# Another order of slots in the fused last attention and output phase of a two-layer adaLN kernel, with a sum tile of its own for the last element

## The chip, the cores and the metric

One core of one Trainium2 chip runs the whole program. The metric is the device time of one execution in microseconds, the median of the runs.

## The reference

Sixteen elements (sequences) of 512 rows and 256 columns go through two layers. Each layer is a residual attention block and a residual feed-forward block, each behind a layer norm with a scale and shift of its own per element and each with a gate. Layer 0 has causal softmax attention and a GELU feed-forward of composed weights. Layer 1, the part that matters here, is:

```
h = _layernorm(x) * (1 + ca) + sa
q, k, v = split(h @ w_attn);  q = elu(q) + 1;  k = elu(k) + 1
y_t = (q_t . sum_{s<=t} k_s v_s) / (q_t . sum_{s<=t} k_s + 1e-6)     # 16 heads of 16
x = x + ga * (y @ w_proj)
h = _layernorm(x) * (1 + cb) + sb
x = x + gb * (h @ (W + lilora)^T + b)
```

Everything is fp32. The matrix products are made as three products of a high and a low part (`PASSES`).

## The kernel before, in words

The program is a chain of phases: setup, softmax attention, weight composition and feed-forward of layer 0, and then `tail_phase`, which holds all of layer 1. Only the last is touched. In it nothing waits for a whole phase: one loop runs over the elements b, and one body of it works on four elements at a time, b+1 (its q, k, v), b (its attention), b-1 (end of its attention) and b-2 (the final product). Bodies -1 to 3 and 14 to 17 are written out, bodies 4 to 13 are a hardware loop.

The 16 heads of an element are four groups g. For each, TensorE makes the diagonal blocks of the scores ("scores", L1181, into the PSUM tiles `st`). ScalarE copies two of the four tiles to `pT` (L982) and GpSimd masks them (L956), VectorE copies and masks the other two (L1092). Then TensorE multiplies with v ("values", L1207, tile `pv`) and adds what earlier chunks contribute (L1216, `before`), from the chunk sums `sums` that VectorE makes (L1103) out of the state products "kv" (L1192). ScalarE copies `pv` out (`oT`, L987), TensorE transposes it ("nrm", L1224), VectorE divides (L1144 to L1152, `on`). "aT" transposes the result (L1276), ScalarE and VectorE split it in high and low (L1030, L1157), "o" is the output projection (L1285), VectorE gates it (L1165), GpSimd adds it to x into the tile `x2` (`add`, L938).

The second norm reads `x2`: statistics and aggregates on VectorE (L193, L202 to L205), 1/sigma on GpSimd (L209, L211), `normalise` on ScalarE (L223), transposes "hT2" (L229), modulation into fp32 and high part on ScalarE (L236, L242), low part on VectorE (L249). "out" is the final product: a bias row (L1265) and 12 matmuls a half (L1270), gated by VectorE (L1119), added to `x2` by GpSimd (`add2`, L943) and stored. The first norm, for element b+2, takes the same steps through "hT", with both parts of its split on VectorE (L255, L257). "qk" parts 0 to 3 are the q and k projections (L1237), each followed by an exponential on ScalarE (L999), a feature step on VectorE (L1126, L1135) and for k by two masked copies on ScalarE (`km`, L1008). "v" is the v projection (L1251, copied at L1024) and "kn" transposes k (L1244, copied at L1014).

The order is written by hand. A body has 30 slots, and every entry of `PLAN` is (slot, what, part, offset of the element, PSUM bank):

```
PLAN = [(0, "scores", 0, 0, None), (1, "nrm", 3, -1, 0), (1, "qk", 2, 0, 1), (2, "kv", 0, 0, 2), (3, "hT2", 0, -2, 0),
...
for at, what, part, off, bank in PLAN:
    for step, later in steps.get(what, ()):
        bb = b + off - (at + later) // SLOTS
```

TensorE follows the list in its order. The other engines go through the slots, and `ACT_STEPS`, `DVE_STEPS` and `POOL_STEPS` say how many slots behind the entry a step of theirs comes. Each engine executes in order, and waits on semaphores say when it may. All transposes and projections share three PSUM tiles `gen`, banks 0 to 2; `bank_free` (L865) waits until the entry that last used the bank has been read. On SP's queue a body issues the load of x for b+2 (L182), the residual and the gate for b-1 (L904, L907) and the store of b-2 (L892).

## Time and profile before

| | us |
|---|---|
| runs: median (lowest, highest) of 3 | 2124.82 (2123.64, 2127.17) |
| profiled execution: its own time | 2128.23 |
| its span | 2126.5 |
| busy over the span: PE, DVE, ACT, POOL | 1886.9, 1404.7, 1066.2, 539.0 |

The span runs from the first to the last instruction of the profile; 1.7 us of the execution's time lie around it. The first scores of the last phase begin at 1477.2, so the last 649 us are its element loop. PE is TensorE's matmuls, DVE VectorE, ACT ScalarE, POOL GpSimd. A busy share is a mean over phases with different limits.

### The profile page before, as it was taken

To read this page: it belongs to the slowest core of one execution; us is meant where nothing else is said; L and a number is where in the kernel's file an instruction comes from. 1 tells how busy PE (TensorE), PEld (TensorE's weight loads), DVE (VectorE), ACT (ScalarE), POOL (GpSimd) and SP (SyncE) were. 2 spreads that over 40 slices of the span, in tenths; PEclk is the share of its full clock that TensorE was granted. 3 is DMA by queue.
4 is the path that set the end of the run, shared out by engine and by line. 5 is a ranking of instruction groups with operands and counts; after the bars stand their busy time and mean duration, and the time that the engine had idled before them with its cause. 6 is when DMAs were issued, how large, how long until landed. Compare 5 with 4: busy or idle time off the path is not lost. (4 is left out here: it accounts for less than half of the span.)

```text
span 2126.5 us, 50311 instructions
## 1 busy us (share of the span) xinstructions
PE 1886.9 (89%) x16538; PEld 1526.7 (72%) x16538; DVE 1404.7 (66%) x4197; ACT 1066.2 (50%) x2001; POOL 539.0 (25%) x802
## 2 busy tenths in 40 slices
PE   5799999999999999949799999996988988988985
PEld 4567667676766676637789999994777777777774
DVE  4678778787877787725456666664666666666662
ACT  1366566566656665524433333333565565655642
POOL 2322222222322232210001111212223323233232
PEclk9899999999999999979999999997999999999996
DMA  2444444444444444249721111101211101001000
GB/s 101 86 86 97 92 93 96 89 96 93 96 89 94 93 96 84 54 102 200 179 78 40 58 41 39 39 31 38 86 34 56 42 32 64 32 32 64 23 34 33
DMA packets 76532, 154.87 MB, mean 73 GB/s; under 512 B 18829, under 2 KB 30566, under 8 KB 76134
## 3 DMA queue, kind: packets, MB, share of 16 engines
q1 hardware_dynamic: 74342, 152.63, 29.8%
q8 instruction: 67, 1.10, 0.2%
q10 hardware_dynamic: 2048, 0.53, 0.1%
q14 instruction: 75, 0.61, 0.1%
HBM read 77.00 MB, written 25.23 MB: 48 GB/s over the span
## 5 line engine op out<-in xcount | busy, mean ns | idle before, releaser
L582 DVE CUSTOM_DVE_ANT_0 soft_nat<-soft_nat,soft_neg_mask 128x512 f32<-128x512 f32 (+3 forms) x1024 | 478.9, 516 | 145.5 <-PE soft_nat L655 131.4
L509 ACT ACTIVATE soft_pT<-soft_st 128x512 f32<-128x512 f32 x640 | 375.2, 598 | 322.5 <-PE soft_st L670 320.6
L487 POOL TENSOR_SCALAR_AFFINE_SELECT soft_pT<-soft_pT 128x256 f32<-128x256 f32 (+1 forms) x384 | 177.2, 483 | 614.1 <-ACT soft_pT L509 574.6
L670 PE MATMUL soft_st<-soft_pack 97*128 97x512 f32 (+3 forms) x1024 | 291.8, 347 | 27.5 <-DMA soft_pack<-soft_mrow 25.3
L655 PE MATMUL soft_nat<-soft_pack 96*128 96x512 f32 (+3 forms) x1024 | 283.2, 338 | 14.2 <-DVE soft_mcol L582 7.6
L655 PEld LDWEIGHTS soft_nat<-soft_pack 96*128 96x128 f32 x1024 | 176.6, 194 | 60.3 <-issue 27.3
L670 PEld LDWEIGHTS soft_st<-soft_pack 97*128 97x128 f32 x1024 | 167.0, 192 | 51.5 <-DMA soft_pack<-soft_mrow 44.8
L1684 ACT ACTIVATE ffn_g<-ffn_up 128x512 f32<-128x512 f32 x128 | 76.7, 599 | 221.8 <-PE ffn_up L1731 220.9
L684 PE MATMUL soft_pv<-soft_pT,soft_vaug 128*32 128x512 f32 (+3 forms) x2048 | 167.8, 446 | 1.5 <-ACT soft_oT L524 1.5
L956 POOL TENSOR_SCALAR_AFFINE_SELECT lin_pT<-lin_pT 128x512 f32<-128x512 f32 x128 | 78.6, 635 | 304.8 <-ACT lin_pT L982 304.8
L1744 PE MATMUL ffn_down<-ffn_w_hi,ffn_g_lo 128*128 128x256 f32 x512 | 144.9, 283 | 0.0
L1744 PE MATMUL ffn_down<-ffn_w_lo,ffn_g_hi 128*128 128x256 f32 x512 | 144.8, 283 | 0.0
L582 DVE DVE_READ_ACCUMULATOR2_ANT soft_mcol<- 128x1 f32 x1024 | 144.4, 141 | 0.0
L1744 PE MATMUL ffn_down<-ffn_w_hi,ffn_g_hi 128*128 128x256 f32 x512 | 144.3, 282 | 0.0
L1092 DVE TENSOR_TENSOR lin_pT<-lin_st,lin_tri 128x512 f32<-128x512 f32 x128 | 82.3, 685 | 75.1 <-PE lin_st L1181 75.1
L684 PEld LDWEIGHTS soft_pv<-soft_pT,soft_vaug 128*32 128x32 f32 x2048 | 54.4, 110 | 103.8 <-issue 99.9
L1708 DVE CAST ffn_g_hi<-ffn_g 128x512 fp32r<-128x512 f32 x128 | 58.3, 456 | 103.8 <-ACT ffn_g L1684 103.8
L209 POOL TENSOR_TENSOR ffn_ln_rstd<-ffn_ln_veps,top_minus_half 128x4 f32<-128x4 f32 x16 | 18.5, 1155 | 377.1 <-DVE ffn_ln_veps L205 377.1
L1710 DVE TENSOR_TENSOR ffn_g_lo<-ffn_g,ffn_g_hi 128x512 fp32r<-128x512 f32 x128 | 103.3, 807 | 4.4
L1744 PEld LDWEIGHTS ffn_down<-ffn_w_hi,ffn_g_hi 128*128 128x128 f32 x512 | 97.6, 191 | 5.3
L1744 PEld LDWEIGHTS ffn_down<-ffn_w_lo,ffn_g_hi 128*128 128x128 f32 x512 | 97.6, 191 | 5.0
L1744 PEld LDWEIGHTS ffn_down<-ffn_w_hi,ffn_g_lo 128*128 128x128 f32 x512 | 97.6, 191 | 0.0
(230 smaller groups left out, 4311.3 us busy)
## 6 DMA issues: line engine op xcount, KB each, us to landing
soft_pack<-soft_split SPq DMA_DIRECT2D x768, 64.0 KB, 2.4
soft_ln_x<-in_x SPq DMA_DIRECT2D x16, 512.0 KB, 3.6
soft_xres<-in_x SPq DMA_DIRECT2D x16, 512.0 KB, 3.9
x_after<-soft_xres SPq DMA_DIRECT2D x16, 512.0 KB, 2.7
comp_raw<-in_b SPq DMA_DIRECT2D x32, 256.0 KB, 5.2
comp_raw<-in_a SPq DMA_DIRECT2D x32, 256.0 KB, 5.0
ffn_x<-x_after SPq DMA_DIRECT2D x16, 512.0 KB, 4.0
x_after<-ffn_x SPq DMA_DIRECT2D x16, 512.0 KB, 2.9
```

The lines of the kernel that those rows point to most:

```text
L487: e.affine_select(out=part, in_=part, pattern=[[0, part.shape[1]], [1, P]], compare_op=ALU.is_ge, fill=0.0, base=0, channel_multiplier=-1) ...
L509: e.activation(dst, bank[:], ACT.Exp, scale=float(HD) ** -0.5).then_inc(s[f"exp{i}_done"], 1)
L582: mm = e.tensor_tensor_reduce(bank[:, at:at + keys], bank[:, at:at + keys], neg_mask[:, S - keys:S], 1.0, LOWEST, ALU.add, ALU.max, cols[: ...
L655: mm = e.matmul(bank[:, at:at + keys], pack[0:MAX_ROW, 0, hd, P * t:P * t + P], pack[0:MAX_ROW, 1, hd, 0:keys], start=(i == 0), stop=True, ...
L670: mm = e.matmul(bank[:, at:at + S - P * t], pack[0:rows, 1, hd, P * t:P * t + P], pack[0:rows, 0, hd, P * t:S], start=True, stop=True, ski ...
L684: mm = e.matmul(pv[32 * hd:32 * hd + 32, P * j:S], vaug[par][:, j, 4 * G + hd, :], pT[G % 2][:, sl, at:at + S - P * j], start=(j == 0), st ...
L956: e.affine_select(out=rows, in_=rows, pattern=[[0, T], [1, P]], compare_op=ALU.is_ge, fill=0.0, base=0, channel_multiplier=-1).then_inc(s[ ...
L1092: e.tensor_tensor(pT[part % 2][:, i, :].rearrange("p (t x) -> p t x", t=T), st[i][:].rearrange("p (t x) -> p t x", t=T), tri[:].rearrange( ...
L1684: e.activation(g32[:, j % 2, :], up[j % 2][:], ACT.Gelu_apprx_tanh).then_inc(s["gelu_done"], 1)
L1708: e.tensor_copy(g[0][:, j % RING, :], g32[:, j % 2, :]).then_inc(s["g_hi_done"], 1)
L1710: e.tensor_tensor(g[1][:, j % RING, :], g32[:, j % 2, :], g[0][:, j % RING, :].bitcast(F32), ALU.subtract).then_inc(s["g_lo_done"], 1)
L1744: mm = e.matmul(bank[:, t % 2 * D:(t % 2 + 1) * D], g[z][:, j % RING, t * P:(t + 1) * P], w2[a][:, j, :], start=(i == 0 and j == 0 and t % ...
```

## The change

`PLAN` has the same entries in another order. "kv 0" keeps its place, but VectorE makes its sums ahead of the feature step. "aT" comes ahead of "hT2", and "hT2" behind "aT 1" and in bank 2. The output projections lie ahead of and behind value group 1. The final product of b-2 moves from slots 11 and 12 to 17 and 19, into the stretch of score group 2, with "kv 1" between its halves. "v 0" stays in bank 0 but moves to slot 28, ahead of the last values in the list, so that its copy falls into the next body. The statistics of both norms, the first norm's normalisations and GpSimd's sums move to later slots, and the second norm's normalisations move to the body after. `x2` has a second tile, which only the last element uses, and `add` of that element has no wait for `add2` of the one before.

```diff
@@ -157,11 +157,11 @@
 class Norm:
 
 
-    def __init__(self, m, x_in, consts, scale, shift, copies, name="ln", x=None):
+    def __init__(self, m, x_in, consts, scale, shift, copies, name="ln", rows_of=None):
         self.x_in, self.k, self.scale, self.shift = x_in, consts, scale, shift
         self.stream = x_in if isinstance(x_in, Stream) else None
-        self.loads = self.stream is None and x is None
-        self.x = self.stream.x if self.stream else m.sb(f"{name}_x", [P, T, D]) if self.loads else x
+        self.loads, self.rows_of = self.stream is None and rows_of is None, rows_of
+        self.x = self.stream.x if self.stream else m.sb(f"{name}_x", [P, T, D]) if self.loads else None
         self.stats = m.sb(f"{name}_stats", [P, T, 6])
         self.mv = m.sb(f"{name}_mv", [P, T, 2])
         self.veps = m.sb(f"{name}_veps", [P, T])
@@ -811,10 +813,15 @@
     b_hi = m.sb("b_hi", [P, D], F32R)
     bias_rows = m.sb("bias_rows", [P, 2, D], F32R)
     pick = m.sb("pick", [P, P], F32R)
-    x2 = m.sb("x2", [P, T, D])
+    x2 = m.sb("x2", [P, 2, T, D])
     gated2 = m.sb("gated2", [P, T, D])
     gate2 = m.sb("gate2", [P, n, D])
-    norm2 = Norm(m, None, consts, *mods2, copies=1, name="ln2", x=x2)
+
+    def sum_of(b):
+
+        return x2[:, 1 if isinstance(b, int) and b == n - 1 else 0]
+
+    norm2 = Norm(m, None, consts, *mods2, copies=1, name="ln2", rows_of=sum_of)
     h2 = norm2.h[0]
 
     st = [m.ps(f"st{i}") for i in range(4)]
@@ -829,18 +836,18 @@
     s = {name: m.sem(name) for name in names.split()}
 
     SLOTS = 30
-    PLAN = [(0, "scores", 0, 0, None), (1, "nrm", 3, -1, 0), (1, "qk", 2, 0, 1), (2, "kv", 0, 0, 2), (3, "hT2", 0, -2, 0),
-            (4, "values", 0, 0, None), (5, "hT2", 1, -2, 1), (5, "qk", 3, 0, 2), (6, "aT", 0, -1, 0), (6, "aT", 1, -1, 1),
-            (7, "scores", 1, 0, None), (8, "nrm", 0, 0, 2), (9, "o", 0, -1, 0), (10, "hT", 0, 1, 1), (11, "hT", 1, 1, 2),
-            (11, "out", 0, -2, 0), (12, "out", 1, -2, 1), (13, "values", 1, 0, None), (14, "o", 1, -1, 2),
-            (15, "scores", 2, 0, None), (16, "kn", 1, 0, 0), (16, "nrm", 1, 0, 1), (17, "qk", 0, 1, 2), (18, "kv", 1, 0, 0),
-            (20, "values", 2, 0, None), (23, "scores", 3, 0, None), (24, "nrm", 2, 0, 1), (24, "qk", 1, 1, 2),
-            (25, "v", 0, 1, 0), (27, "values", 3, 0, None), (28, "v", 1, 1, 1), (29, "kn", 0, 1, 2)]
-    STATISTICS = (0, 4, 5, 6)
-    STATISTICS2 = (18, 18, 20, 20)
-
-    ACT_STEPS = {"scores": (("copy", 1),), "values": (("oT", 2),), "hT": (("hT", 1),), "hT2": (("hT2", 1),), "v": (("v", 2),),
-                 "aT": (("aT", 1),), "kn": (("kn", 1),), "qk": (("ex", 1), ("km", 4))}
+    PLAN = [(0, "scores", 0, 0, None), (1, "nrm", 3, -1, 0), (2, "qk", 2, 0, 1), (2, "kv", 0, 0, 2), (3, "aT", 0, -1, 0),
+            (4, "values", 0, 0, None), (6, "aT", 1, -1, 1), (6, "hT2", 0, -2, 2), (7, "qk", 3, 0, 0), (8, "scores", 1, 0, None),
+            (9, "nrm", 0, 0, 1), (9, "hT2", 1, -2, 2), (10, "o", 0, -1, 0), (11, "values", 1, 0, None), (13, "hT", 0, 1, 1),
+            (13, "hT", 1, 1, 2), (14, "o", 1, -1, 0), (15, "scores", 2, 0, None), (16, "kn", 1, 0, 1), (17, "nrm", 1, 0, 2),
+            (17, "out", 0, -2, 0), (18, "kv", 1, 0, 1), (19, "out", 1, -2, 2), (20, "values", 2, 0, None), (22, "qk", 0, 1, 0),
+            (23, "scores", 3, 0, None), (24, "nrm", 2, 0, 1), (25, "qk", 1, 1, 2), (28, "v", 0, 1, 0),
+            (27, "values", 3, 0, None), (28, "v", 1, 1, 1), (29, "kn", 0, 1, 2)]
+    STATISTICS = (10, 11, 12, 13)
+    STATISTICS2 = (22, 22, 25, 25)
+
+    ACT_STEPS = {"scores": (("copy", 1),), "values": (("oT", 2),), "hT": (("hT", 1),), "hT2": (("hT2", 1),),
+                 "v": (("v", 2),), "aT": (("aT", 1),), "kn": (("kn", 1),), "qk": (("ex", 1), ("km", 4))}
     DVE_STEPS = {"scores": (("copy", 1),), "kv": (("sums", 1),), "hT": (("hT", 2),), "hT2": (("lo2", 3),), "nrm": (("nrm", 1),),
                  "aT": (("aT", 2),), "o": (("o", 2),), "out": (("out", 2),), "qk": (("feat", 2),)}
     POOL_STEPS = {"scores": (("mask", 2),)}
@@ -934,19 +941,20 @@
 
                 rows = slice(2 * i, 2 * i + 2)
                 e.wait_ge(s["gated_done"], 2 * b + i + 1)
-                since(e, s["y_done"], 2 * (b - 1) + i + 1)
-                e.tensor_tensor(x2[:, rows, :], xres[:, rows, :], gated[:, rows, :], ALU.add).then_inc(s["x_done"], 1)
+                if not isinstance(b, int) or b < n - 1:
+                    since(e, s["y_done"], 2 * (b - 1) + i + 1)
+                e.tensor_tensor(sum_of(b)[:, rows, :], xres[:, rows, :], gated[:, rows, :], ALU.add).then_inc(s["x_done"], 1)
 
             def add2(b, i):
                 rows = slice(2 * i, 2 * i + 2)
                 e.wait_ge(s["gated2_done"], 2 * b + i + 1)
-                e.tensor_tensor(gated2[:, rows, :], gated2[:, rows, :], x2[:, rows, :], ALU.add).then_inc(s["y_done"], 1)
+                e.tensor_tensor(gated2[:, rows, :], gated2[:, rows, :], sum_of(b)[:, rows, :], ALU.add).then_inc(s["y_done"], 1)
 
             def body(b):
                 for slot_ in range(SLOTS):
-                    if slot_ == 11 and valid(b + 2, n):
+                    if slot_ == 15 and valid(b + 2, n):
                         norm.rsqrt(e, b + 2)
-                    if slot_ == 22 and valid(b - 1, n):
+                    if slot_ == 27 and valid(b - 1, n):
                         norm2.rsqrt(e, b - 1)
                     for step, g, bb, _ in due(POOL_STEPS, b, slot_):
                         for i in range(2):
@@ -955,10 +963,10 @@
                             e.sem_inc(s["masking"], 1)
                             e.affine_select(out=rows, in_=rows, pattern=[[0, T], [1, P]], compare_op=ALU.is_ge, fill=0.0,
                                             base=0, channel_multiplier=-1).then_inc(s["masked"], 1)
-                    if slot_ in (14, 16) and valid(b - 2, n):
-                        add2(b - 2, (slot_ - 14) // 2)
-                    if slot_ in (15, 18) and valid(b - 1, n):
-                        i = (slot_ - 15) // 3
+                    if slot_ in (20, 22) and valid(b - 2, n):
+                        add2(b - 2, (slot_ - 20) // 2)
+                    if slot_ in (21, 23) and valid(b - 1, n):
+                        i = (slot_ - 21) // 2
                         if i == 0:
                             e.wait_ge(s["xres_loaded"], 16 * b)
                         add(b - 1, i)
@@ -969,10 +977,10 @@
         def _(e):
             def body(b):
                 for slot_ in range(SLOTS):
-                    if slot_ in (13, 14, 15, 16) and valid(b + 2, n):
-                        norm.normalise(e, b + 2, slot_ - 13)
-                    if slot_ in (23, 24, 25, 26) and valid(b - 1, n):
-                        norm2.normalise(e, b - 1, slot_ - 23)
+                    if slot_ in (18, 19, 20, 21) and valid(b + 2, n):
+                        norm.normalise(e, b + 2, slot_ - 18)
+                    if slot_ in (2, 3, 4, 5) and valid(b - 2, n):
+                        norm2.normalise(e, b - 2, slot_ - 2)
                     for step, part, bb, bank in due(ACT_STEPS, b, slot_):
                         if step == "copy":
@@ -1072,14 +1080,14 @@
                     if valid(b + 2, n):
                         if slot_ in STATISTICS:
                             norm.statistics(e, b + 2, STATISTICS.index(slot_))
-                        if slot_ == 10:
+                        if slot_ == 14:
                             norm.variance(e, b + 2)
                     if valid(b - 1, n):
                         for t in range(T):
                             if slot_ == STATISTICS2[t]:
                                 e.wait_ge(s["x_done"], 2 * (b - 1) + t // 2 + 1)
                                 norm2.statistics(e, b - 1, t)
-                        if slot_ == 21:
+                        if slot_ == 26:
                             norm2.variance(e, b - 1)
                     for step, part, bb, bank in due(DVE_STEPS, b, slot_):
                         if step == "copy":
```

The rows below are the body of the hardware loop as it is issued; the names are those of the code with `lin_` ahead, and the lines of the changed kernel's last phase lie 7 or 8 higher.

TensorE, from the state products of chunk group 0 ("kv 0") to the k projection, first before and then with the change:

```order
L1192 MATMUL lin_gen<-lin_vaug,lin_kn 32x192 x4
L1192 MATMUL lin_gen<-lin_vaug,lin_kn 32x128 x4
L1192 MATMUL lin_gen<-lin_vaug,lin_kn 32x64 x4
L229 MATMUL lin_gen<-top_ident,lin_ln_n 128x128 x4
L1200 REGISTER_ALU
L1207 MATMUL lin_pv<-lin_pT,lin_vaug 32x128 x16
L1216 MATMUL lin_pv<-lin_qT,lin_sums 128x128 x3
L865 REGISTER_ALU
L229 MATMUL lin_gen<-top_ident,lin_ln_n 128x128 x4
L1237 MATMUL lin_gen<-lin_ln_h_hi,lin_w_hi 128x512 x2
```

```order
L1200 MATMUL lin_gen<-lin_vaug,lin_kn 32x192 x4
L1200 MATMUL lin_gen<-lin_vaug,lin_kn 32x128 x4
L1200 MATMUL lin_gen<-lin_vaug,lin_kn 32x64 x4
L1284 MATMUL lin_gen<-top_ident,lin_on 128x128 x4
L1208 REGISTER_ALU
L1215 MATMUL lin_pv<-lin_pT,lin_vaug 32x128 x16
L1224 MATMUL lin_pv<-lin_qT,lin_sums 128x128 x3
L872 REGISTER_ALU
L1284 MATMUL lin_gen<-top_ident,lin_on 128x128 x4
L231 MATMUL lin_gen<-top_ident,lin_ln_n 128x128 x4
L872 ISA
L1245 MATMUL lin_gen<-lin_ln_h_hi,lin_w_hi 128x512 x2
```

A set of aT transposes has taken the place of the hT2 transposes ahead of the values, and the second set and hT2 0 follow behind the sums' product.

VectorE, around the chunk sums 0, behind the divide step of group 3; before and with the change:

```order
L1126 TENSOR_SCALAR lin_low<-lin_ex 128x512
L1135 SCALAR_TENSOR_TENSOR lin_qT<-lin_gen,lin_low 128x512
L1097 ISA
L50 REGISTER_ALU
L1103 TENSOR_TENSOR lin_sums<-lin_gen,lin_own 128x768
L193 BN_STATS lin_ln_stats<-lin_ln_x 128x6 x3
L247 ISA
L249 TENSOR_TENSOR lin_ln_h_lo<-lin_ln_h,lin_ln_h_hi 128x512
L1124 REGISTER_ALU
L50 REGISTER_ALU
```

```order
L1111 TENSOR_TENSOR lin_sums<-lin_gen,lin_own 128x768
L1132 REGISTER_ALU
L1134 TENSOR_SCALAR lin_low<-lin_ex 128x512
L1143 SCALAR_TENSOR_TENSOR lin_qT<-lin_gen,lin_low 128x512
L1164 ISA
L1165 TENSOR_TENSOR lin_aT_lo<-lin_gen,lin_aT_hi 128x512
L1164 REGISTER_ALU
L1165 TENSOR_TENSOR lin_aT_lo<-lin_gen,lin_aT_hi 128x512
L249 ISA
L251 TENSOR_TENSOR lin_ln_h_lo<-lin_ln_h,lin_ln_h_hi 128x512
L1132 REGISTER_ALU
```

The sums come ahead of the feature step of q, the three statistics behind them are gone, and the aT_lo steps come ahead of the low half of the second norm and of the k feature step.

VectorE, around the chunk sums 1, behind the divide step of group 1; before and with the change:

```order
L193 BN_STATS lin_ln_stats<-lin_x 128x6 x2
L1124 REGISTER_ALU
L50 REGISTER_ALU
L1126 TENSOR_SCALAR lin_low<-lin_ex 128x512
L1135 SCALAR_TENSOR_TENSOR lin_qT<-lin_gen,lin_low 128x512
L1097 REGISTER_ALU
L1103 TENSOR_TENSOR lin_sums<-lin_gen,lin_own 128x768
L193 BN_STATS lin_ln_stats<-lin_x 128x6 x2
```

```order
L1127 TENSOR_TENSOR lin_gated<-lin_gen,lin_gate 128x512
L1105 REGISTER_ALU
L1111 TENSOR_TENSOR lin_sums<-lin_gen,lin_own 128x768
L1127 TENSOR_TENSOR lin_gated<-lin_gen,lin_gate 128x512
L195 BN_STATS lin_ln_stats<-lin_x 128x6 x2
L1132 REGISTER_ALU
L50 REGISTER_ALU
L1134 TENSOR_SCALAR lin_low<-lin_ex 128x512
L1143 SCALAR_TENSOR_TENSOR lin_qT<-lin_gen,lin_low 128x512
```

The statistics and the feature step that stood ahead of the sums stand behind them, and the gated halves of the final product stand around them.

## Rows read from the trace of the kernel before

**Rows 1.** Windows: one full body, the last element's body, what follows.

```profile
core 0: us, PE busy (x) PEld busy (x) DVE busy (x) ACT busy (x) POOL busy (x), PEclk, DMA share, GB/s
1735.66:1774.60 38.94, 34.73 (x475) 29.54 (x474) 25.47 (x62) 22.33 (x41) 12.90 (x16) 1.00 0.12 44
2046.27:2082.58 36.31, 28.60 (x427) 24.14 (x426) 19.15 (x44) 16.60 (x31) 11.19 (x14) 0.96 0.10 35
2082.58:2126.50 43.92, 22.41 (x104) 19.45 (x104) 11.09 (x25) 8.73 (x14) 8.82 (x8) 0.66 0.06 24
```

**Rows 2.** Waits of TensorE, 1478 to 2090: us in total, times, longest us.

```profile
PE lin_pv L1216 <- DVE lin_sums L1103: 30.1, 32, 1.4
PE lin_gen L1285 <- DVE lin_aT_lo L1157: 17.9, 15, 1.2
PE lin_pv L1207 <- issue: 9.5, 15, 3.2
PE lin_gen L1265 <- DVE lin_gated L1165: 7.1, 13, 0.9
```

**Rows 3.** Timeline of TensorE: start us, us, instruction, count, [idle before, ended by].

```profile
1699.80 0.86 PE L1192 MATMUL lin_gen<-lin_vaug,lin_kn 128*32 128x192 f32 x24
...
1701.18 1.08 PE L1207 MATMUL lin_pv<-lin_pT,lin_vaug 128*32 128x128 f32 x32
...
1702.75 0.94 PE L1216 MATMUL lin_pv<-lin_qT,lin_sums 128*128 128x128 f32 x6 [0.50 <-DVE lin_sums L1103]
...
1709.63 0.48 PE L1285 MATMUL lin_gen<-lin_w_hi,lin_aT_hi 128*128 128x256 f32 x2 [1.23 <-DVE lin_aT_lo L1157]
...
1712.75 0.50 PE L1265 MATMUL lin_gen<-lin_bias_rows,lin_pick 128*128 128x512 f32 x1 [0.53 <-DVE lin_gated L1165]
...
1714.52 0.40 PE L1265 MATMUL lin_gen<-lin_bias_rows,lin_pick 128*128 128x512 f32 x1
...
1726.14 0.94 PE L1216 MATMUL lin_pv<-lin_qT,lin_sums 128*128 128x128 f32 x6 [1.40 <-DVE lin_sums L1103]
1727.01 1.17 PE L1181 MATMUL lin_st<-lin_qT,lin_km 32*128 32x128 f32 x32
1728.11 0.66 PE L1224 MATMUL lin_gen<-top_ident,lin_oT 128*128 128x128 f32 x4
1728.52 0.71 PE L1237 MATMUL lin_gen<-lin_ln_h_hi,lin_w_hi 128*128 128x512 f32 x2
...
1729.98 0.40 PE L1251 MATMUL lin_gen<-lin_w_hi,lin_ln_h_hi 128*128 128x256 f32 x2
...
1732.02 1.08 PE L1207 MATMUL lin_pv<-lin_pT,lin_vaug 128*32 128x128 f32 x32 [0.45 <-issue]
```

**Rows 4.** Timeline of VectorE: chunk sums, and two feature minimums.

```profile
1701.75 0.95 DVE L1103 TENSOR_TENSOR lin_sums<-lin_gen,lin_own 128x768 f32<-128x768 f32 x1
...
1723.83 0.60 DVE L1126 TENSOR_SCALAR lin_low<-lin_ex 128x512 f32<-128x512 f32 x1 [0.15 <-ACT lin_ex L999]
...
1732.02 0.43 DVE L1126 TENSOR_SCALAR lin_low<-lin_ex 128x512 f32<-128x512 f32 x1 [1.58 <-ACT lin_ex L999]
```

**Rows 5.** Timelines of ScalarE and GpSimd in the same body.

```profile
1711.92 1.45 ACT L236 ACTIVATE lin_ln_h<-lin_gen,top_mods 128x512 f32<-128x512 f32 x2 [1.85 <-PE lin_gen L229]
...
1728.95 1.09 ACT L223 ACTIVATE lin_ln_n<-lin_x,lin_ln_nmr,lin_ln_rstd 128x256 f32<-128x256 f32 x2 [1.24 <-POOL lin_ln_nmr L211]
1729.95 1.06 ACT L982 ACTIVATE lin_pT<-lin_st 128x512 f32<-128x512 f32 x2
...
1722.86 1.29 POOL L938 TENSOR_TENSOR lin_x<-lin_xres,lin_gated 128x512 f32<-128x512 f32 x1
```

**Rows 6.** Timeline at the end of the phase: TensorE, VectorE, GpSimd.

```profile
2079.09 1.13 PE L1207 MATMUL lin_pv<-lin_pT,lin_vaug 128*32 128x128 f32 x32 [3.24 <-issue]
...
2102.49 0.69 DVE L1165 TENSOR_TENSOR lin_gated<-lin_gen,lin_gate 128x512 f32<-128x512 f32 x1 [0.75 <-PE lin_gen L1285]
...
2103.31 1.26 POOL L938 TENSOR_TENSOR lin_x<-lin_xres,lin_gated 128x512 f32<-128x512 f32 x1
```

More of the change, by code:

```diff
@@ L184, in rows @@
     def rows(self, b, t):
-        return self.x[:, ds(b, 1), t, :].rearrange("p o d -> p (o d)") if self.stream else self.x[:, t, :]
+        if self.stream:
+            return self.x[:, ds(b, 1), t, :].rearrange("p o d -> p (o d)")
+        return self.x[:, t, :] if self.loads else self.rows_of(b)[:, t, :]
     def statistics(self, e, b, t):
```

## The prediction

> **What bounds the kernel now.** The change touches only the last phase, so I first cut that phase at its score groups, with the windows view. One body of the element loop lasts 38.94 us, of which TensorE works 34.73, VectorE 25.47, ScalarE 22.33 and GpSimd 12.90, all at a granted clock of 1.00, the full 2.4 GHz [rows 1]. No engine but TensorE is near the body's length, so what a body can lose is TensorE's 4.21 us of idle. The second view is the list of waits of TensorE over the phase: the chunk sums of VectorE 30.1 us, the low half of the transposed attention output (aT_lo) 17.9, an "issue" wait ahead of a value group 9.5, and the gated product ahead of the bias row 7.1 [rows 2]. The third view is TensorE's timeline of one body; it shows each of these at its place: 0.50 us before the first chunk-sum product, 1.23 before the first output projection, 0.53 before the bias row, 1.40 before the second chunk-sum product, 0.45 before the last value group [rows 3]. Their sum is 4.11, so nearly all of the 4.21 has a name. Full bodies are those of elements 2 to 14, thirteen; eight of them lie between 1735.66 (element 7) and 2046.27 (element 15), 38.83 us each. Elements 0 and 1 have fewer parts, and the last element and the bodies behind it have their own stretches of 36.31 and 43.92 us [rows 1].
>
> **What becomes of each wait.** I walk the new body, from the first score group at 0. From one start to the next TensorE takes 1.10 us for scores, 0.41 for four transposes, and 1.46 for a q or k projection [rows 3]; everything else is read in the same way.
>
> *Chunk sums 0.* Before, VectorE multiplied the sums behind the q feature step and began at 1701.75, 1.95 after the state products began at 1699.80 [rows 3, 4]. Now the sums stand ahead of that step, and VectorE waits for the products alone: 0.86 for them, 0.07 to be seen, 0.95 for the sums, 1.88 altogether. TensorE does more in that time: 1.38 for the state products and a set of transposes, and 1.0 for the values (1.08 with their drain), 2.4 in all. The 0.50 goes. The transposes put there (aT 0) need the normalised rows of group 3, ready 3.4 after the body's start, and TensorE comes to them at 3.9: free.
>
> *Output projection.* Its 1.23 us waited for aT_lo, which stood on VectorE behind a k feature step. Now the two aT steps are made early, one ahead of value group 0, and the first projection comes after score group 1. It no longer waits for aT_lo but for its PSUM bank 0, which the k feature step must have read. That step stands on VectorE behind the low half of the second norm (hT2 0). I take this as a new wait. From the end of the hT2 transposes: 1.45 of ScalarE for two modulations, 0.69 for the low half (the gated product, of the same size, stands for it), 0.43 for the minimum and 0.69 for the rest of the feature step, and four hand-overs of 0.1: 3.7. TensorE covers it with a projection (1.5), scores (1.1) and eight transposes (0.8), 3.4. So 0.3 is left [rows 3 to 6]; with one activation ahead of the modulations it could be 0.8, with overlaps 0. I take 0.35.
>
> *Bias row.* Before, one output projection stood directly ahead of the final product, whose bank it shared. Now a score group and two sets of transposes (1.9 together) stand between them, against 0.07 + 0.69 for the gated product; VectorE also has the two splits of the next h ahead of it (a 0.43 and a 0.69 each, 2.2) and ends almost as TensorE arrives. 0 to 0.3; I take 0.1 in place of 0.53.
>
> *Chunk sums 1.* The state products now lie between the two halves of the final product: 1.77 + 1.0 of TensorE work stand between them and the sums' product, against 1.0 for the sums. The statistics of the second norm have left the stretch ahead of the sums. The 1.40 goes.
>
> *Last value group.* ScalarE began its two score copies 2.94 after the scores began, because two normalisations that waited 1.24 for GpSimd stood ahead; they ended at 1731.01, and the masks let TensorE go on at 1732.02, 1.0 later [rows 3, 5]. The normalisations are moved to the next body. The copies then begin some 1.3 after the scores, the masks end at 3.4, and TensorE arrives at 4.5. The 0.45 goes.
>
> So 4.11 becomes 0.45 and the body 35.3 us by this count. Counted from start to start the waits are larger, since the drain of the pipeline ahead of each is lost as well; all starts added up in the new order give 34.0 without a wait and 34.6 with the two. I take 35.0, 3.9 less than now. 13 x 3.9 = **50.7 us**.
>
> **What is moved at no cost.** The norm's four statistics, its four normalisations and the GpSimd sums go to other slots. VectorE's 25.5 and ScalarE's 22.3 of 35 leave room [rows 1]. The thinnest cover is at the seam of two bodies: k feature step, two masked copies of k, oT 3, the v copies (now after the seam), kn, scores, all serial. By my walk v 1 is copied 0.2 us before the bank is wanted by q 2. If 0.2 is lost there, each body pays what is beyond it. The load of x for element b+2 keeps its place on SP's queue behind the store of b-2; its first reader is now 12 us into the body, no longer at the body's start, so it stays hidden. The store is triggered later by some 8 us and its buffer is needed a body later.
>
> **First and last bodies.** Elements 0 and 1 have little work to put into the gaps; I allow them a quarter and a half of 3.9, 3.0 together. The last element's body takes 36.31 to the normalising transposes at 2082.58; the 3.24 us wait ahead of its last values [rows 6] shrinks to 1.9 (3.4 for the masks less 1.5 of work), and the four other waits go as in a full body, 3.7 with what they leave, and 0.5 of pipeline drain: 5.5 less. The very last bodies get longer. Both output projections now precede the final product there and share bank 0 with it: one more gated product (0.69, with hand-overs 0.85) on the path, 0.5 for the second hT2 set, which waits for the bank of the first. GpSimd's add of the last element (1.28) still stands behind the add2 of the one before, which comes 1.3 later. Before, the last add began at 2103.31, right behind the last projection's gated product at 2102.49 [rows 6]. Together 2.6 more. **The own sum tile** is worth 0: it drops a wait for add2, and GpSimd executes that add2 ahead of the add anyway. Sum of this part: 3.0 + 5.5 - 2.6 = **5.9 us**.
>
> **Sum.** 56.6 us off the profiled execution's 2128.23 gives 2071.6. The median of the runs is 2124.82, 3.4 lower; from it the forecast is **2068 us**. A measurement of this kernel can tell about 0.2%, or 4 us, from no change.
>
> **A row that speaks against it.** The minimum of a feature step took 0.60 us at 1723.83, and 0.43 at 1732.02. In the first case GpSimd was adding, from 1722.86 for 1.29 us [rows 4, 5]. So it lost 0.17 beside an add. The change moves the four adds to the stretch before the q feature step of the next element. By my walk the last add ends 0.4 before that step begins, so I count nothing; bounded by the rows it is 0 to 0.17, or up to 1.28 if the step were held for a whole add. The Trainium skill ("SBUF — State Buffer", "Who interferes with whom") says that VectorE in its two-port modes and GpSimd take one shared port pair in turn, and the one that comes second is blocked for the whole instruction. The 0.17 here agrees with a block that was nearly over. By that rule an add that slips by half a microsecond would hold the step for the rest of the add, not for 0.17.
>
> **Rivals.**
> *B, the seam gives part back* (0.15). The add slips over the feature step, or the seam's 0.2 us is not there; the serial run k feature, masked k, oT, v copies then holds q 2 or the first scores. Speaks for it: almost everything at the seam is serial and the row above. Against: the same run took as long before and TensorE did not wait in it. Price: up to 1.28 less the 0.2, so 1.1 per body, 14 us: 2082.
> *C, slower than before* (0.04). The second norm's normalisations now feed hT2 in the body after, and TensorE, in order, stands still at hT2 0 with the k projection, scores 1 and the output projection behind it. They need 1/sigma from GpSimd, which follows the later adds, the masks and the aggregates. In my walk it is ready 4 us before ScalarE wants it. Each microsecond beyond those 4 costs one per body; from 8.4 us late on, the whole gain is lost, and at 9 the time is 2068 + 13 x 5 = 2133. Against it: now 4.8 us pass from the end of an add (1724.15) to the first normalisation at 1728.95 [rows 5]; in the new order some 10 lie between the last add and that place.
> *D, it does not do what it says* (0.03): TensorE's new waits are as long as the old, because copies and masks of a score group (3.4 us from the scores' start) are met by less work somewhere. Against it: every value group has 3.0 us or more of work ahead of it by count. 2121 to 2129.
>
> **How the numbers follow.** The forecast has 0.78. Its own range: body of 34.0 (no wait at all) gives 13 us less than 35.0, of which I allow 10: 2058. A body of 35.8 gives 10 more: 2078. To reach 8 in 10 with B I go to 2084. Faster by over 0.2%: 0.78 + 0.15 = 0.93; within 0.2%: 0.03; slower: 0.04.
>
> **What would show it.** Right: bodies of 34.6 to 35.4 us; no wait for chunk sums in TensorE's list (30.1 us now); the wait for aT_lo gone, a wait of 0.2 to 0.5 per body for the k feature step ahead of the first projection; the wait ahead of the last values gone; from 2082.58's counterpart to the end about 46.5 us, not 43.9. Wrong: a wait of TensorE at hT2 (C), at oT 3, q 2 or the first scores (B), a feature minimum of over 0.6 us (B), or a body above 36.

## The result, and the profile of the changed kernel

| | before | changed |
|---|---|---|
| median (range; runs) in one measurement, us | 2125.99 (2123.64 to 2135.15; 4) | 2060.98 (2057.11 to 2063.32; 4) |
| profiled execution, us | 2128.23 | 2060.87 |
| its span, us | 2126.5 | 2059.1 |

The ratio is 0.9685, with a 95% interval of 0.9652 to 0.9717: 3.15% faster. The forecast was 2068 us in a range of 2058 to 2084.

The windows of the changed kernel, cut as in [rows 1] (full body of element 8, the last element's body up to the normalising transposes of its group 3, what follows); columns as there:

```profile
1738.71:1773.80 35.09, 34.66 (x473) 29.59 (x472) 25.11 (x62) 22.28 (x41) 13.45 (x16) 1.00 0.14 49
1984.04:2014.20 30.16, 27.68 (x427) 23.47 (x426) 19.25 (x44) 16.40 (x32) 11.20 (x14) 1.00 0.13 41
2014.20:2059.10 44.90, 19.50 (x104) 16.67 (x104) 11.25 (x25) 10.95 (x18) 8.71 (x8) 0.68 0.06 24
```

TensorE works 34.66 us in a body, as before (34.73); its idle time fell from 4.21 to 0.43. Its list of waits from 1470 us to the end (us in total, times, longest us):

```profile
PE lin_gen L231 <- ACT lin_ln_n L225: 9.8, 2, 9.3
...
PE lin_gen L1273 <- DVE lin_gated L1173: 3.2, 12, 0.8
...
PE lin_gen L1293 <- DVE lin_kT L1143: 2.4, 11, 0.3
...
PE lin_pv L1224 <- DVE lin_sums L1111: 1.1, 3, 0.6
```

The sums' 30.1 us in 32 waits [rows 2] are 1.1 in 3, the low half of aT and the "issue" wait ahead of the values are gone from the full bodies. What is left of a body's waits stands in TensorE's timeline (start, us, instruction, count, [idle before, ended by]):

```profile
1749.78 0.50 PE L1293 MATMUL lin_gen<-lin_w_hi,lin_aT_hi 128*128 128x256 f32 x2 [0.22 <-DVE lin_kT L1143]
...
1757.90 0.50 PE L1273 MATMUL lin_gen<-lin_bias_rows,lin_pick 128*128 128x512 f32 x1 [0.21 <-DVE lin_gated L1173]
```

These are the two waits that the prediction kept, at 0.22 (forecast 0.35) and 0.21 (forecast 0.1).

For the waits that went, the same body shows by how much each operand is early. VectorE, GpSimd and TensorE:

```profile
1746.28 0.69 DVE L1165 TENSOR_TENSOR lin_aT_lo<-lin_gen,lin_aT_hi 128x512 fp32r<-128x512 f32 x1 [0.78 <-ACT lin_aT_hi L1038]
1760.68 0.96 DVE L1111 TENSOR_TENSOR lin_sums<-lin_gen,lin_own 128x768 f32<-128x768 f32 x1
...
1767.74 1.23 POOL L964 TENSOR_SCALAR_AFFINE_SELECT lin_pT<-lin_pT 128x512 f32<-128x512 f32 x2 [1.52 <-ACT lin_pT L990]
...
1763.41 0.94 PE L1224 MATMUL lin_pv<-lin_qT,lin_sums 128*128 128x128 f32 x6
...
1770.17 1.08 PE L1215 MATMUL lin_pv<-lin_pT,lin_vaug 128*32 128x128 f32 x32
```

The low half of aT is done at 1746.97, 2.8 us before the first projection; the sums of chunk 1 at 1761.64, 1.8 before their product; the masks ahead of the last values at 1768.97, 1.2 before them. The sums of chunk 0 are done 0.4 before theirs.

**Where the time went.** For both profiled executions the last phase is cut at its first transposes (1452.74 and 1447.71), the first scores of elements 0, 2 and 15, and the end:

| stretch, us | before | changed | difference | forecast |
|---|---|---|---|---|
| phases ahead | 1452.74 | 1447.71 | -5.0 | 0 |
| first transposes to first scores | 24.51 | 20.03 | -4.5 | 0 |
| elements 0 and 1 | 64.47 | 60.61 | -3.9 | -3.0 |
| elements 2 to 14 | 504.55 | 455.69 | -48.9 | -50.7 |
| element 15 and what follows | 80.23 | 75.06 | -5.2 | -2.9 |

The first line is not the change: its code is the same, and in the 14 profiles of all kernels here the phase began anywhere from 1444.30 to 1454.41 us. That scatter is why the experiments below are read by stretches of the trace, which repeat (elements 2 to 14 took 455.69 us here and 455.71 in a second profile of the same kernel), and by medians only beside them. "The phase" is from its first transposes to the end: 673.8 us before, 611.4 changed.

### The profile page after: what moved, and what is told of

The parts are those of the page before. It is cut to its first block and busy times, and to the rows that moved or that the text cites. A ratio compares the mean times of both kernels' runs of the same rounds, so it can differ in the third digit from the quotient of the medians.

```text
span 2059.1 us, 50300 instructions
## 1 busy us (share of the span) xinstructions
PE 1874.0 (91%) x16538; PEld 1517.0 (74%) x16538; DVE 1397.3 (68%) x4197; ACT 1065.8 (52%) x2001; POOL 545.4 (26%) x802
```

## The experiments

The theory under test is the prediction's: each of TensorE's waits went for the reason that the walk gave, and what is left hangs on VectorE's order. The rivals are that something else made the gain (the own tile, the start of the phase), or that a removed wait only comes back elsewhere. Of the waits that went, only that for the sums of chunk 0 is put back by an experiment; for the other three, which together are larger, the reason rests on the rows above.

### One sum tile

```diff
-    x2 = m.sb("x2", [P, 2, T, D])
+    x2 = m.sb("x2", [P, 1, T, D])
-        return x2[:, 1 if isinstance(b, int) and b == n - 1 else 0]
+        return x2[:, 0]
-                if not isinstance(b, int) or b < n - 1:
-                    since(e, s["y_done"], 2 * (b - 1) + i + 1)
+                since(e, s["y_done"], 2 * (b - 1) + i + 1)
```

> The changed kernel with a single sum tile again, so that the sums of the last element wait for the second adds of the one before. The main theory (the order of the slots alone makes the gain; GpSimd's own order puts those second adds ahead in any case) expects the same time, within 3 us of the changed kernel, about 2061, and the same 9.3 us wait of the last element's norm transposes. The rival, that the own tile for the last element carries a part of the gain, expects the end stretch (44.9 us from the third score group's norm transposes of the last element) to grow by over 1 us.

Bodies 35.12 us, from element 15's scores to the end 74.95 us (75.06), the phase 611.3 (611.4). The median, 2066.85 us (2054.78 to 2076.44), lies outside the 3 us expected; its profile puts 3.6 us of that in the phases ahead. The own tile is worth nothing.

### The sums behind the feature step again

```diff
-(1, "nrm", 3, -1, 0), (2, "qk", 2, 0, 1), (2, "kv", 0, 0, 2)
+(1, "nrm", 3, -1, 0), (1, "qk", 2, 0, 1), (2, "kv", 0, 0, 2)
```

> The changed kernel with one step put back: the projection of q 2 in slot 1 again, so that VectorE takes its feature step before the chunk sums of 0. The main theory (the waits for the sums went because VectorE took them before the feature step) expects the values of score group 0 to wait .4 to .8 us for the sums in each of the 14 full bodies again, bodies of 35.5 to 35.9 us in place of 35.1, and 6 to 11 us in all, about 2069. The rival (the waits went because the other moves left VectorE idle there, and this one does nothing) expects bodies of 35.1 and the time of the changed kernel.

TensorE's timeline of this kernel, at the first chunk-sum product:

```profile
1715.66 0.94 PE L1224 MATMUL lin_pv<-lin_qT,lin_sums 128*128 128x128 f32 x6 [0.50 <-DVE lin_sums L1111]
```

Bodies 35.62, elements 2 to 14 6.6 us longer, the phase 7.0; median 2066.53. The wait is the order of VectorE's two steps, as the walk had it.

### The same step alone, in the kernel before

```diff
-(1, "nrm", 3, -1, 0), (1, "qk", 2, 0, 1), (2, "kv", 0, 0, 2)
+(1, "nrm", 3, -1, 0), (2, "qk", 2, 0, 1), (2, "kv", 0, 0, 2)
```

> The kernel before with this one step alone: the projection of q 2 in slot 2, its feature step behind the chunk sums of 0. If the walk of the prediction holds, the .50 us wait for the sums goes from each full body, 38.9 becomes 38.4, and 13 of them with the parts of the first bodies give 6 to 8 us, 2118 to 2120. The rival says that the wait is only passed on, since the feature step of q 2 and with it the second score group come .4 us later: bodies of 38.9 still, 2125.

Neither held: 38.75 us in place of 38.94, so 0.19 of the 0.50. TensorE and VectorE in one body of it:

```profile
1735.49 0.94 PE L1216 MATMUL lin_pv<-lin_qT,lin_sums 128*128 128x128 f32 x6
1736.59 0.66 PE L229 MATMUL lin_gen<-top_ident,lin_ln_n 128*128 128x128 f32 x4 [0.16 <-DVE lin_qT L1135]
```

```profile
1734.12 0.96 DVE L1103 TENSOR_TENSOR lin_sums<-lin_gen,lin_own 128x768 f32<-128x768 f32 x1 [0.74 <-PE lin_gen L1192]
1735.00 0.42 DVE L193 BATCH_NORM_STATS2 lin_ln_stats<-lin_ln_x 128x6 f32<-128x256 f32 x1
1735.33 0.41 DVE L1126 TENSOR_SCALAR lin_low<-lin_ex 128x512 f32<-128x512 f32 x1
1735.85 0.69 DVE L1135 SCALAR_TENSOR_TENSOR lin_qT<-lin_gen,lin_low 128x512 f32<-128x512 f32 x1
```

TensorE no longer waits for the sums; but the hT2 transposes behind them use the bank that the feature step of q must have read, and that step is now the later one. In the changed kernel a set of transposes in that same bank stands at the same place, and it does not wait:

```profile
1744.21 0.69 DVE L1143 SCALAR_TENSOR_TENSOR lin_qT<-lin_gen,lin_low 128x512 f32<-128x512 f32 x1
...
1744.96 0.66 PE L1284 MATMUL lin_gen<-top_ident,lin_on 128*128 128x128 f32 x4
```

The transposes begin 0.78 us after the sums' product, against 1.10 above. What differs ahead of them is the statistic at 1735.00: it stands between the sums and the feature step and delays the latter by 0.33, and the change moves it away. Without it the feature step would have ended at 1736.21, just before TensorE came; that is arithmetic on the rows, not a run. The waits do not come off one at a time. The median is 2119.52 (ratio 0.9996, 0.9975 to 1.0017): not to be told from no change.

### The last element's sum first

```diff
+                    last = isinstance(b, int) and b == n
+                    if last and slot_ in (20, 22):
+                        if slot_ == 20:
+                            e.wait_ge(s["xres_loaded"], 16 * b)
+                        add(b - 1, (slot_ - 20) // 2)
+                    if last and slot_ == 27:
+                        add2(b - 2, 0)
+                        add2(b - 2, 1)
```

VectorE's statistics and variance move with them, to slots 17 and 18 of that body.

> The changed kernel, and in the last body alone GpSimd makes the sums of the last element ahead of both second adds of the one before, into the tile of their own, with VectorE's statistics right behind them. The main theory (the 9.27 us wait of the last norm transposes is the chain sum, statistics, 1/sigma, normalisation, started late because of GpSimd's order) expects that wait to shrink to 1 to 3 us and the time to fall by 6 to 8 us, to about 2054. The rival (the last element's sum waits for its own gated product, not for the order) expects the wait to stay above 7 us and the time within 2 us of the changed kernel.

In the changed kernel, and then in this one, TensorE waits for the last element's normalised rows as follows:

```profile
2040.03 1.09 PE L231 MATMUL lin_gen<-top_ident,lin_ln_n 128*128 128x128 f32 x4 [9.27 <-ACT lin_ln_n L225]
```

```profile
2039.37 0.63 PE L231 MATMUL lin_gen<-top_ident,lin_ln_n 128*128 128x128 f32 x4 [1.27 <-ACT lin_ln_n L225]
```

The stretch from element 15's scores to the end is 68.28 us in place of 75.06: the main theory's size. So the tile alone does nothing, and the tile with the order on GpSimd and VectorE that it permits is worth 6.8 us, give or take the 1.1 by which two profiles of the changed kernel differ in this stretch (below). The median, 2059.11 (ratio 0.9698, 0.9669 to 0.9726), is not to be told from the changed kernel's, and the 2054 expected was not reached.

### Two attempts at the waits that are left

First, the k projection ahead of hT2 0:

```diff
-(6, "aT", 1, -1, 1), (6, "hT2", 0, -2, 2), (7, "qk", 3, 0, 0)
+(6, "aT", 1, -1, 1), (7, "qk", 3, 0, 0), (7, "hT2", 0, -2, 2)
```

> The changed kernel with the projection of k 3 issued ahead of the last layer's transposes 0 in slots 6 to 7, so that VectorE's feature step of k 3 comes earlier. The main theory (the wait of .22 us of output projection 0 is for that feature step, through the buffer they share) expects that wait to go or shrink to under .1, bodies of 34.8 to 35.0 in place of 35.11, 2 to 5 us in all. The rival (VectorE is behind there for other work, or the later transposes make a wait of their own for their bank) expects bodies of 35.1 or longer.

Second, the gated product of projection 1 ahead of the splits of the next h:

```diff
-"hT": (("hT", 2),)
+"hT": (("hT", 3),)
-"o": (("o", 2),)
+"o": (("o", 1),)
```

> The changed kernel with the gated product of output projection 1 ahead of the splits of the next element's transposes on VectorE in slot 15. The main theory (the bias matmul's wait of .21 us is for that gated product, which stands behind the splits) expects the wait to go and bodies of 34.8 to 35.0 in place of 35.11, 2 to 5 us in all. The rival (the splits come later in turn, and the q projection or VectorE's mask work waits for them) expects 35.1 or longer.

Both took their wait away and made the body longer: 35.65 and 35.47 us (medians 2070.62 and 2070.14). TensorE of the first, then TensorE and VectorE of the second:

```profile
1728.62 0.50 PE L1293 MATMUL lin_gen<-lin_w_hi,lin_aT_hi 128*128 128x256 f32 x2 [0.26 <-DVE lin_gated L1173]
```

```profile
1731.24 0.48 PE L1273 MATMUL lin_gen<-lin_bias_rows,lin_pick 128*128 128x512 f32 x1
...
1734.74 0.50 PE L1273 MATMUL lin_gen<-lin_bias_rows,lin_pick 128*128 128x512 f32 x1 [0.79 <-DVE lin_on L1160]
```

```profile
1730.57 0.69 DVE L259 TENSOR_TENSOR lin_ln_h_lo<-lin_ln_h,lin_ln_h_hi 128x512 fp32r<-128x512 f32 x1
1731.18 0.42 DVE L257 CAST lin_ln_h_hi<-lin_ln_h 128x512 fp32r<-128x512 f32 x1
1731.64 1.02 DVE L259 TENSOR_TENSOR lin_ln_h_lo<-lin_ln_h,lin_ln_h_hi 128x512 fp32r<-128x512 f32 x1
1732.58 1.28 DVE L1100 TENSOR_TENSOR lin_pT<-lin_st,lin_tri 128x512 f32<-128x512 f32 x2
...
1734.26 0.42 DVE L1160 TENSOR_TENSOR lin_on<-lin_gen,lin_rec 128x256 f32<-128x256 f32 x1
```

VectorE is busy 72% of a body, yet from a gated product to the next divide step it has no gap. What is put ahead there pushes back the step behind, and TensorE waits for that one, through the bank it reads. The rival held in both.

Part of the loss is of another kind. In each, a low-half subtraction of VectorE, 0.69 elsewhere, runs beside one of GpSimd's masks: 1.02 in the second (above, at 1731.64), 1.12 in the first. GpSimd in the second, VectorE in the first:

```profile
1731.48 1.67 POOL L964 TENSOR_SCALAR_AFFINE_SELECT lin_pT<-lin_pT 128x512 f32<-128x512 f32 x2 [1.22 <-ACT lin_pT L990]
```

```profile
1724.76 1.12 DVE L251 TENSOR_TENSOR lin_ln_h_lo<-lin_ln_h,lin_ln_h_hi 128x512 fp32r<-128x512 f32 x1
```

So 0.33 of the 0.79 us wait is that, and the 0.43 lost in the first is more than its new wait of 0.26. How the orders would do without it was not run.

### Two moves of the change taken back

The second normalisation in the body of its sums, and q 0 of the next element in bank 2:

```diff
-                    if slot_ in (2, 3, 4, 5) and valid(b - 2, n):
-                        norm2.normalise(e, b - 2, slot_ - 2)
+                    if slot_ in (25, 26, 27, 28) and valid(b - 1, n):
+                        norm2.normalise(e, b - 1, slot_ - 25)
```

> The changed kernel with the second normalisation on ScalarE back in the body of its sums, in slots 25 to 28, instead of slots 2 to 5 of the next. The main theory (GpSimd's sums end at 1766.2, .3 us ahead of VectorE's statistics tail and about 7 us ahead of the body's end, and 1/sigma follows only then, so that ScalarE must stand ahead of the exponentials of the next k projection) expects ScalarE to wait 2 us or more there, the seam to wait with it, and bodies of 36.5 to 38.5, 20 to 45 us more in all. The rival (ScalarE has room at the seam) expects bodies within .2 us of 35.1.

```diff
-(22, "qk", 0, 1, 0)
+(22, "qk", 0, 1, 2)
```

> The changed kernel with the projection of the next q in bank 2, the bank of the k projection behind it, as in the kernel before. The main theory (the 4.5 us that the start of the phase lost, from the first transposes to the first scores, were the k projection's wait for VectorE's feature step of q in the same bank) expects the stretch from the first transposes to the first scores to be 4 us longer again, 24 us, with a wait of 2 us or more in it, and up to .6 us more in each full body, 4 to 14 us in all. The rival (the start is shorter for another cause, a clock that rises sooner) expects 20.0 us there, and no change in the bodies.

ScalarE and TensorE of the first:

```profile
1759.65 1.09 ACT L225 ACTIVATE lin_ln_n<-lin_x,lin_ln_nmr,lin_ln_rstd 128x256 f32<-128x256 f32 x2 [4.31 <-POOL lin_ln_nmr L213]
1760.65 0.57 ACT L1007 ACTIVATE lin_ex<-lin_gen 128x512 f32<-128x512 f32 x1
```

```profile
1762.65 0.52 PE L1252 MATMUL lin_gen<-top_ident,lin_kT 128*128 128x128 f32 x3 [1.84 <-DVE lin_kT L1143]
```

Bodies of 37.9 to 39.5 us; the phase 663.6 us, 52 more and so above the 20 to 45 expected; median 2112.42 (ratio 0.9947, 0.9929 to 0.9965). Moving the normalisation into the next body is thus the part without which the new places of the sums would give back some 50 us of the gain.

The second: bodies 35.74, with a wait of 0.34 for the feature step of q, and 23.51 us from the first transposes to the first scores in place of 20.03 (20.52 in the repeat); median 2076.46. So the bank is worth 0.6 us in every body, and 3.0 to 3.5 at the start of the phase, 15 in the whole phase (626.5). At the start 2.32 of it are the wait itself; the rest is that TensorE ran at the lower clock behind it: the three products of the k projection took 1.22, 1.06 and 1.06 us there, and 0.94, 0.62 and 0.63 in the changed kernel. The rest of the 4.5 is no part of the change: the kernel before with one step moved, whose start is unchanged, took 23.49.

### The splits apart

`DVE_STEPS` as in the second attempt above, and:

```diff
                         if step == "sums":
+                            if part == 1 and valid(b + 1, n):
+                                since(e, s["qk_ready"], 4 * (b + 1))
+                                norm.split(e, b + 1, 1, 0)
-                        if step == "hT":
+                        if step == "hT" and (part == 0 or isinstance(b, int) and b == -1):
```

> The changed kernel with the gated product of output projection 1 right behind that projection, and the two splits of the next element's normalised rows behind it and apart: the first ahead of the mask work of score group 2, the second between the first gated product of the last layer and the sums of chunk 1. The theory so far (with the splits together and late, VectorE ran from the gated product to the normaliser's attention rows without a gap, so that the second bias waited .8 us for the bank those rows are read from) expects both waits to be under .1 us: the .46 us that the gated product's place gave up to the first bias stay, bodies of 34.6 to 34.8 in place of 35.11, 5 to 7 us in all. The rival (VectorE is full there in any order) expects 35.1 to 35.5, and a wait of the values of group 2 for the sums, or of the q projection for the second split.

VectorE, GpSimd and TensorE in one body:

```profile
1725.26 0.69 DVE L1129 TENSOR_TENSOR lin_gated<-lin_gen,lin_gate 128x512 f32<-128x512 f32 x1
1725.87 0.42 DVE L257 CAST lin_ln_h_hi<-lin_ln_h 128x512 fp32r<-128x512 f32 x1
1726.33 1.67 DVE L259 TENSOR_TENSOR lin_ln_h_lo<-lin_ln_h,lin_ln_h_hi 128x512 fp32r<-128x512 f32 x1
1727.91 0.94 DVE L1114 TENSOR_TENSOR lin_sums<-lin_gen,lin_own 128x768 f32<-128x768 f32 x1
```

```profile
1726.04 1.40 POOL L951 TENSOR_TENSOR lin_gated<-lin_gated,lin_x 128x512 f32<-128x512 f32 x1 [1.46 <-DVE lin_gated L1129]
1727.59 1.54 POOL L946 TENSOR_TENSOR lin_x<-lin_xres,lin_gated 128x512 f32<-128x512 f32 x1
```

```profile
1728.91 0.94 PE L1226 MATMUL lin_pv<-lin_qT,lin_sums 128*128 128x128 f32 x6 [0.23 <-DVE lin_sums L1114]
```

Both old waits at the bias rows are gone, but the subtraction that took 0.69 takes 1.67 beside GpSimd's addition, and the sums come late by it: 34.92 us. In element 1, where GpSimd adds still earlier, the same costs a wait of 2.8. Both theories had a part in it; the median is 2060.63, the changed kernel's 2060.98.

Together with the last sum first:

> The splits apart, and the last element's sum first in the last body. If the two are independent the gains add: bodies of 34.6 to 34.8 and an end that is 6.8 us shorter, 11 to 14 us under the changed kernel, about 2050. If they are not, the end stretch from the last element's first scores is over 68.8 us, where the other kernel with the sum first had 68.3.

Bodies 34.90, the end stretch 69.86 us, the phase 607.1; median 2058.49. The 11 to 14 us expected did not come: the phase is 4.3 shorter, since element 1 took 35.54 us in place of 31.50. The 68.8 that was to tell them apart was too fine: two profiles of the changed kernel differ there by 1.1 (75.06 and 76.18), with a granted clock of 0.67 and 0.60 in its last 40 us.

### The second split ahead of the additions

On top of the kernel with the last sum first; bodies up to element 1 keep `DVE_STEPS`:

```diff
+    DVE_LATER = dict(DVE_STEPS, hT=(("hT", 3),), o=(("o", 1),))
+                    start = isinstance(b, int) and b <= 1
+                    for step, part, bb, bank in due(DVE_STEPS if start else DVE_LATER, b, slot_):
-                        if step == "hT":
+                        if step == "hT" and (start or part == 0):
                         if step == "nrm":
...
+                            if part == 1 and not start and valid(b + 1, n):
+                                since(e, s["qk_ready"], 4 * (b + 1))
+                                norm.split(e, b + 1, 1, 0)
```

> The last element's sum first, and from the third body on the gated product ahead and the second split between the normaliser's attention rows and the first gated product of the last layer, so that it is done before GpSimd's additions begin. The theory (the kernel with the splits apart lost half of its gain because the second split ran beside GpSimd's addition and took 1.67 us in place of .69) expects that split at .69 to .75 us, no wait of the values of group 2 for the sums, and full bodies of 34.5 to 34.7 in place of 35.11, with body 1 at 31.5 again; with the shorter end 12 to 15 us under the changed kernel. The rival (VectorE is full there, beside an addition or not) expects the wait to come back at the second bias or at the feature step of q, and bodies of 34.9 or more.

> The changed kernel unedited, on the same chip as the kernel beside it. All theories expect the bodies of its first profile, 35.11 us, and 20.0 to 20.5 us from the first transposes of the phase to its first scores; what differs from its first time then lies in the phases ahead, and shows how much of a difference between two kernels the chip and the run make.

| on one chip | median (range; runs), us | ratio to before (95%) | bodies | phase |
|---|---|---|---|---|
| last sum first, split ahead | 2050.95 (2043.65 to 2058.54; 5) | 0.9664 (0.9643 to 0.9685) | 34.77 | 602.1 |
| changed kernel again | 2060.18 (2057.67 to 2065.57; 5) | 0.9717 (0.9700 to 0.9733) | 35.11 | 613.0 |

This kernel beats both, the changed one by 9 us (by 11 in the phase; 12 to 15 were expected, of which 6.6 are the shorter end). All of these splits take 0.69 us, no wait for the sums is left in the full bodies, and the third group's stretch is 9.61 us in place of 10.08. But the body is 34.77, above the 34.7 expected, since the stretch of group 0 grew from 8.66 to 8.81. VectorE and GpSimd at the seam show why:

```profile
1736.37 0.86 DVE L1143 TENSOR_SCALAR lin_low<-lin_ex 128x512 f32<-128x512 f32 x1 [1.31 <-ACT lin_ex L1016]
```

```profile
1735.67 1.27 POOL L947 TENSOR_TENSOR lin_x<-lin_xres,lin_gated 128x512 f32<-128x512 f32 x1
```

The additions now start later, and the last one is still running when the feature step of q begins: 0.86 us in place of 0.43. That is rival B of the prediction, made by this kernel. The 0.43 runs down the seam (k feature, masked k, oT, v copies), and 0.15 of it reaches TensorE.

## Why the prediction was right, and where it was not

The forecast by terms came to 56.6 us off the profiled execution; 67.4 were measured there, and the median fell by 65.0. The stretches that the terms speak of gave 57.9; the start of the phase gave 4.5 that no term had, and the phases ahead 5.0 that are not the change. So the account of the full bodies was right, and the 7 us between forecast and median are a missing term and scatter. The median lies 3 us inside the end of the range; with a larger missing term it would have left it, so that part is luck. Step by step:

- **Sums, aT_lo, last values: gone, in the rows as walked.** For the sums of chunk 0 the order of sums and feature step was shown by taking it back. The reasons of the other three are argued from the times at which their operands are ready. What the walk did not say is that the move of one step is worth 0.19 without the others, and 0.51 with them.
- **The two waits kept: 0.43 measured in place of 0.45**, in other shares. The body was taken as 35.0, between 34.6 (starts added up) and 35.3 (waits subtracted); it is 35.11, and the term 48.9 in place of 50.7. Half of that difference is the body, and half the elements at both ends of the thirteen: elements 2, 3 and 14 took 38.57, 38.57 and 38.04 us before, not 38.94. That a wait costs more than its idle time is shown by the third group: 0.47 came back with a wait of 0.21, since the drain ahead of it goes as well.
- **The start of the phase: the term that was missing.** The prediction's list of parts has no move of q 0 out of the bank of k 1, and no look at the body ahead of element 0. In the full bodies the walk took it for granted that the k projection has no wait, which without that move costs the 0.6 us above. Ahead of element 0 the k projection waited for the feature step of q, behind a table load of ScalarE. TensorE and ScalarE before:

```profile
1467.04 1.22 PE L1237 MATMUL lin_gen<-lin_ln_h_hi,lin_w_hi 128*128 128x512 f32 x2 [2.32 <-DVE lin_qT L1135]
```

```profile
1463.90 1.28 ACT L999 ACT_TABLE_LOAD   x1
```

and TensorE after, the same projection without a wait:

```profile
1459.48 0.94 PE L1245 MATMUL lin_gen<-lin_ln_h_hi,lin_w_hi 128*128 128x512 f32 x2
```

  3.0 to 3.5 us of the 4.5 are the bank's, by the experiment.
- **Elements 0 and 1: 3.9 in place of 3.0.** About 1.2 of it is a spell at a lower clock in the profile of before (below): with one step moved, element 0 took 28.99 us in place of 31.03, and only 0.87 of that lies in the group of the sums.
- **The end: -6.15 and +1.0 in place of -5.5 and +2.6.** In the first, the wait ahead of the last values is 1.63 in place of 3.24 (forecast 1.9), and the sums' product behind them 0.94 in place of 1.65, at the higher clock, which no term had. The second was oversized, and its parts did not come as counted. GpSimd and TensorE of the changed kernel there:

```profile
2033.58 1.26 POOL L946 TENSOR_TENSOR lin_x<-lin_xres,lin_gated 128x512 f32<-128x512 f32 x1
...
2042.71 1.12 PE L231 MATMUL lin_gen<-top_ident,lin_ln_n 128*128 128x128 f32 x4 [1.59 <-ACT lin_ln_h_hi L244]
```

  The last add was to come 2.1 us later behind the normalising transposes and came 1.4 earlier: 19.4 behind those at 2014.20, against 20.7 before. The clock is in this: the final product ahead of it took 0.40 us a pair of matmuls, in place of 0.63 before. The second hT2 set, counted at 0.5, cost 1.4: the first set began at 2040.03, and the bias row came 6.3 behind it in place of 4.9. The last 1.0 is a final product that ran longer at the lower clock. "The own tile is worth 0" held, for the reason given, and the same reason hid some 6.8 us: GpSimd's order keeps the last sum behind two additions that nobody waits for.
- **The margin at the seam: 0.27 us** from the end of the last addition (1766.23) to the feature minimum (1766.50), where 0.4 was counted. It held, so rival B did not occur. Rival C, the second norm too late for TensorE, did not occur either; its neighbour, the normalisation left in its body, costs some 50 us.
- **The phases ahead: 5.0 us** between the two profiles are no effect of the change, and no term could have had them.

## What to carry to other kernels

Walk each shared buffer, not only each wait that the profile lists: three of the effects here (the start, the passed-on wait of the single step, the second bias row) are a PSUM bank whose reader comes late. An engine that is 72% busy can be full between two of its steps, and there a reorder mostly chooses which wait is paid. Where VectorE and GpSimd both work, note for each step that is moved what the other one does beside it: that had a part in four of the reorders here. A second tile gains nothing until the order of the work that uses it is changed too.

## What the runs showed of the hardware

**VectorE beside GpSimd.** A feature minimum or a subtraction of VectorE, with all operands in SBUF, that starts while GpSimd adds ends 0.28 us (the minimum, 0.43 alone) or 0.56 us (the subtraction, 0.69 alone) after the addition does: 1724.43 against 1724.15 [rows 4, 5], 1737.23 against 1736.94, 1728.00 against 1727.44. So it is held for the rest of the addition, and loses the overlap less some 0.14 us: 0.17, 0.43 and 0.98. GpSimd's masks do the same: the subtraction of 1.02 us ended at 1732.66, 0.54 after the first of the two masks (1732.12), and that of 1.12 at 1725.88, 0.55 after the second of its two (1725.33). The sums, which read PSUM, took their usual 0.94 beside the second addition, and the two statistics at 1763.60 in the changed kernel their usual 0.75 beside the addition at 1763.53. The Trainium skill ("SBUF — State Buffer", "Who interferes with whom") describes this as an exclusive lock that is held for the whole instruction; the rows agree with it, and the prediction's remark that half a microsecond of slip would cost the rest of the add was borne out by the last kernel.

**The clock.** In the profile of before, after waits of 0.77 and 0.93 us in the first body, the values ran at the lower of the two clock levels (1.2 GHz). The windows view there, and the same place in the kernel with the one step moved (columns as in [rows 1]):

```profile
1488.00:1492.00 4.00, 3.07 (x39) 2.35 (x39) 3.52 (x14) 2.91 (x5) 1.65 (x3) 0.69 0.01 4
```

```profile
1486.00:1490.00 4.00, 3.60 (x75) 3.00 (x75) 3.01 (x11) 2.93 (x6) 1.38 (x2) 1.00 0.00 0
```

A granted clock of 0.69 against 1.00 (0.50 from 1490 to 1491): value products of 1.94 and 1.61 us in place of 1.08 and 0.94. The same waits of 0.77 and 0.93 stand in both, and only the wait for the sums ahead of them was shorter, 0.21 in place of 1.07; that this was the cause is argued, not shown.
